# Second attention: the additive mask written into the score banks by ScalarE instead of added by identity products on TensorE

**Profile.** The page is one execution under the profiler, slowest core; times in us unless marked ns, Lnnn a source line. Parts: engine busy times, 40 slices in busy tenths (PEclk is TensorE's granted clock), DMA queues, the critical chain, the costliest instruction groups (busy, mean ns, idle before and its releaser), DMA issues.

```text
span 948.8 us, 20283 instructions
## 1 busy us (share of the span) xinstructions
PE 904.1 (95%) x7332; PEld 808.2 (85%) x7332; DVE 775.3 (82%) x2108; ACT 481.4 (51%) x1019; POOL 461.0 (49%) x663
## 2 busy tenths in 40 slices
PE   6899999999899999999899999999979999999997
PEld 4889999998699999988798898898868888888885
DVE  5799999999767777756788898899878898888874
ACT  2454434343588888886443343344444444444442
POOL 2223433433476666645223333333157777777762
PEclk9799999999999999999999999999999999999999
DMA  9120000000000000001000000000000000000000
GB/s 339 51 102 2 2 2 1 2 2 1 1 2 1 1 1 1 2 1 54 1 2 2 2 2 2 1 2 2 1 1 1 23 23 23 1 23 23 23 23 22
DMA packets 6371, 18.32 MB, mean 19 GB/s; under 512 B 896, under 2 KB 3072, under 8 KB 5760
## 3 DMA queue, kind: packets, MB, share of 16 engines
q1 hardware_dynamic: 5552, 16.52, 4.6%
q10 hardware_dynamic: 720, 0.50, 0.2%
HBM read 12.83 MB, written 4.19 MB: 18 GB/s over the span
## 4 chain that ended last, share of the span: by engine, by line
PE 74%; ACT 9%; DVE 7%; POOL 6%; issue 3%; DMA 1%; SPq 0%; POOLq 0%; DVEq 0%; ACTq 0%
PE a_psO L1156 15%; PE s_psY L1374 9%; PE s_psH L1363 9%; PE f_psGU L1779 7%; PE a_psQ L1118 6%; PE a_psT L1145 6%; PE a_psS L1097 6%; PE f_psY L1771 5%; ACT a_qTs L1050 4%; ACT a_prob L1043 3%; PE a_psQ L1106 2%; POOL f_hval L1636 2%; POOL f_hres L1642 2%; PE a_psS L1090 2%; PE a_psY L1106 2%
## 5 line engine op out<-in xcount | busy, mean ns | idle before, releaser
L1156 PE MATMUL a_psO<-vblk,a_prob 128*128 128x51 f32 (+1 forms) x1280 | 150.4, 273 | 0.0
L1156 PEld LDWEIGHTS a_psO<-vblk,a_prob 128*128 128x128 f32 x1280 | 150.1, 194 | 0.0
L1779 PE MATMUL f_psGU<-late_wgu,f_xTs 128*128 128x512 f32 (+1 forms) x576 | 140.0, 387 | 3.1 <-ACT f_silu L1717 3.1
L896 DVE TENSOR_REDUCE a_mx<-a_psS 128x4 f32<-128x308 f32 x256 | 115.3, 471 | 26.1 <-PE a_psS L1097 23.4
L1031 ACT COPY a_xTs<-a_psQ 128x256 f32<-128x256 f32 x64 | 23.8, 372 | 208.0 <-PE a_psQ L1106 208.0
L1043 ACT ACTIVATE a_prob<-a_psT 128x512 f32<-128x512 f32 (+1 forms) x192 | 101.1, 527 | 39.0 <-PE a_psT L1145 38.2
L1779 PEld LDWEIGHTS f_psGU<-late_wgu,f_xTs 128*128 128x128 f32 x576 | 103.1, 190 | 17.6 <-DVE f_xTs L1512 3.4
L1145 PE MATMUL a_psT<-ident,a_shifted 128*128 128x128 f32 x640 | 106.1, 280 | 9.9 <-ACT a_prob L1043 6.7
L904 DVE TENSOR_TENSOR a_shifted<-a_psS,a_mx 128x308 f32<-128x308 f32 x256 | 114.8, 469 | 0.0
L1374 PEld LDWEIGHTS s_psY<-e_w,s_hid 128*128 128x128 f32 x768 | 100.0, 188 | 10.1 <-POOL s_hid L1294 4.9
L1000 POOL TENSOR_TENSOR a_rstd<-a_mv,expo 128x1 f32<-128x1 f32 x64 | 15.1, 237 | 189.1 <-DVE a_mv L932 189.1
(11 more groups left out here) (175 smaller groups left out, 1823.1 us busy)
## 6 DMA issues: line engine op xcount, KB each, us to landing
out_x<-x SPq DMA_DIRECT2D x7, 512.0 KB, 2.6
x<-in_x SPq DMA_DIRECT2D x3, 1024.0 KB, 13.5
w<-in_w SPq DMA_DIRECT2D x1, 2304.0 KB, 9.1
w<-in_w SPq DMA_DIRECT2D x2, 1024.0 KB, 18.2
a_mask<-in_mask SPq DMA_DIRECT2D x4, 308.0 KB, 3.8
wat<-in_att SPq DMA_DIRECT2D x1, 1024.0 KB, 21.3
x<-in_x SPq DMA_DIRECT2D x1, 768.0 KB, 9.5
wat<-in_att SPq DMA_DIRECT2D x2, 256.0 KB, 5.2
```

The lines of the kernel that those rows point to most:

```text
L896: nc.vector.tensor_reduce(mx[:, u, j * BH:(j + 1) * BH], psS[j][:, 0:BH * KV].rearrange("p (h k) -> p h k", k=KV), AX.X, ALU.max).then_inc ...
L1156: mm = nc.tensor.matmul(psO[:, CH[c] * VW:(CH[c] + n) * VW], prob[:, u, c * P:(c + 1) * P], vblk[:, t // R, c * NJ * VW:(c * NJ + n) * VW] ...
L1779: mm = nc.tensor.matmul(psGU[:, n0:n1], xTs[:, u, a, k * P:(k + 1) * P], wgu[:, b, k, n0:n1], start=(n == 0), stop=(n == len(TERMS) - 1))
```

**Starting point.**

| what | us |
|---|---|
| time before, median of 3 runs (lowest to highest) | 953.28 (951.37 to 955.21) |
| profiled execution, its own time | 950.62 |
| its span | 948.8 |
| busy in the span: TensorE (PE), VectorE, ScalarE, GpSimd | 904.1, 775.3, 481.4, 461.0 |
| mask products (L1090) on TensorE: count, first and last start | 128, 445.8 to 672.8 |
| first attention, stretch 150 to 200 (50 us): PE, VectorE, ScalarE busy | 49.57, 47.93, 21.39 |
| second attention, stretch 560 to 610: PE, VectorE, ScalarE busy | 49.60, 44.34, 19.14 |
| second attention, stretch 610 to 660: PE, VectorE, ScalarE busy | 49.60, 46.33, 19.18 |

**Reference program.**

```python
scores = jnp.einsum('bhqd,bhkd->bhqk', q, k) / jnp.sqrt(jnp.float32(HD))
scores = jnp.where(mask[:, None, :, :] == 0, jnp.float32(-1e+20), scores)
attn = jax.nn.softmax(scores, axis=-1)
vals = jnp.einsum('bhqk,bhkd->bhqd', attn, v)
vals = vals.transpose(0, 2, 1, 3).reshape(b, nq, D)
return vals @ W_o + b_o
```

**Patch.** For every tile but the first of the second attention, ScalarE copies the mask into each score bank as soon as VectorE has read that bank for the tile before. It does so for two banks after the second of its three exponentials and for two after the third. TensorE waits for these four copies in place of the four reads, and starts with the score products. Tile 0 keeps the identity products.

```diff
         if l:
-            self.mb_set = sm("mb_set")
+            self.mb_set, self.seeded = sm("mb_set"), sm("seeded")
...
+        def mask_seeds(t, j0, j1):
+
+            if t % R == 0 and j0 == 0:
+                wait(act, self.mb_set, t // R + 1)
+            for j in range(j0, j1):
+                wait(act, self.shifted_ready, NB * (t - 1) + j + 1)
+                nc.scalar.copy(self.psS[j][:, 0:BH * KV].rearrange("p (h k) -> p h k", k=KV),
+                               self.mb[:, t * KV:(t + 1) * KV].unsqueeze(1).broadcast_to([P, BH, KV])
+                               ).then_inc(self.seeded, 1)
...
             if valid(i - 1):
                 exponents(i - 1, v, 1)
+            if l and i >= 0 and valid(i + 1):
+                mask_seeds(i + 1, 0, 2)
+            if valid(i - 1):
                 exponents(i - 1, v, 2)
+            if l and i >= 0 and valid(i + 1):
+                mask_seeds(i + 1, 2, NB)
...
-            if l and t % R == 0:
-                pe.wait_ge(self.mb_set, t // R + 1)
-            wait(pe, self.shifted_ready, NB * t)
-            if l:
+            if l and t > 0:
+                wait(pe, self.seeded, NB * t)
+            else:
+                wait(pe, self.shifted_ready, NB * t)
+            if l and t == 0:
+                pe.wait_ge(self.mb_set, 1)
                 for j in range(NB):
                     nc.tensor.matmul(psS[j][:, 0:BH * KV].rearrange("p (h k) -> p h k", k=KV), identb[:],
```

**Predicted.** TensorE was taken to bound the second attention, with VectorE the next limit. From 953.3 us, 16.4 us came off for mask products over 31 tiles and 2 us were added back for lost gain: 939 us, range 934 to 945 us.

**Effect.** The kernel now needs 1.6% less time.

| | before | after |
|---|---|---|
| median (lowest to highest), us | 952.33 (949.35 to 955.21), 4 runs | 937.72 (936.96 to 939.05), 4 runs |
| span of the profiled execution, us | 948.8 | 936.3 |
| PE / VectorE / ScalarE busy, us | 904.1 / 775.3 / 481.4 | 892.5 / 774.5 / 521.2 |

The ratio is 0.9842, with a 95% interval of 0.9811 to 0.9873: 14.6 us of the medians, 12.5 us of the two profiled spans.

The account below looks back on a forecast made before the run.

Parts of the forecast that it names:

- What bounds the stage: Second attention: TensorE sets the pace, busy 49.60 of 50 us; its mask products take 0.53 to 0.55 of 7.15 us per tile.
- Pricing the removal by the twin stage: Second attention: without mask products its period falls to the first attention's 6.62 us, worth 0.53 us per tile, 16.4 us over 31.
- ScalarE has room: Second attention: four added copies of 0.42 us, 1.7 us per tile, fit on ScalarE, which is busy 2.7 us per tile.
- The seeds: Mask copies in the score banks, second attention: last ends at about 6.1 us, 0.5 us before score products due at 6.6.
- the way to the slower side: Second attention: copies of 0.8 us would release the scores, ending 1.1 us late, giving 970 us; slower by over 0.5%: 0.05.
- VectorE as the next limit: Second attention: VectorE is busy 6.34 us per tile, and 6.63 us in the last stretch, already the new period.
- The 2 us taken off: Second attention: part of the gain lost to VectorE in the last stretch and at the start, where TensorE idles more; 2 us.
- The early part: Start of the second attention: part of the gain is lost where TensorE idles more, within the 2 us taken off.

**Why the prediction was right.**

**What bounds the stage: right.** The prediction said that TensorE sets the pace of the second attention and that the four mask products are 0.53 us of every tile's 7.15 us. With the products gone the period is 6.62 us, in 21 tiles in a row. The main cause of the 14.6 us is this removal. With the mask left out altogether, so that the products are gone and nothing stands in for them, the kernel took 934.38 us and, measured again beside the changed kernel, 937.79 against 938.69 us. With products and copies both in place it took 952.87 us, beside 952.47 for the kernel before. From tile 3 to tile 31 the traces agree to 0.1 us: 186.04 us with copies and no products, 186.07 with neither, 200.42 with both, 200.41 with products alone. The removal gives the gain there, and the copies cost nothing.

**Pricing the removal by the twin stage: right.** The first attention runs the same pipeline without a mask and had 6.62 us per tile before the change. The second now has the same to 0.01 us. That period, which agrees with the 0.53 us of the chain of waits, was a better price than the products' own busy time in the profile (22.6 us for 128, that is 0.71 us for four).

**ScalarE has room: right, the details rough.** A copy was put at 0.42 us; its record shows 0.439 us, and two in a row take 0.78 us. The seeds were to land 0.5 us early; they end 0.94 us before the scores start. Counted from the start of the tile's score products, the last copy ends at 606.33 - 600.72 = 5.6 us, where 6.1 was foreseen. Part of the difference is that copies in a row take 0.39 us each. The larger part is a step that did not come true: the third exponential was to come 0.3 us later, as two copies go ahead of it. They run while it waits for its transposes anyway. It starts 605.26 - 604.75 = 0.51 us after those begin, where it was 606.18 - 605.71 = 0.47 before. With every copy made twice the slack is overspent: the period rose by 1.01 us at full clock, the copies entered the chain of waits, and the time was 985.44 us. So the way to the slower side that the prediction named exists, at copies twice as long as they are. It had put the period at 7.7 us for copies of 0.8 us, and it was 7.63 with two of 0.39 us; its 970 us were 15 too few, as the granted clock also fell to half in twelve of the 28 steps after tile 3, which took 18.0 us more.

**VectorE as the next limit: right in place, a little too dear.** The 2 us taken off were to be lost to it late in the stage and to idle time of TensorE early. Five late tiles take 6.72 to 6.82 us, a loss of 0.8 us, and in three of them the chain of waits is VectorE alone. With the mask left out the same five tiles take 6.73 to 6.83 us. The early part was wrong: where the clock stayed full, in the kernel without the mask, the steps to tiles 1, 2 and 3 gained 0.55, 0.53 and 0.55 us, all that there was to gain.

**What the prediction did not have: the clock.** In the profiled execution of the changed kernel 3.1 us more were lost, as the granted clock was half from 463.4 to 470.2 us: the steps to tiles 2 and 3 took 9.69 and 7.46 us, where they take 7.44 and 6.62 at full clock without the mask. The change is not needed for such a stretch. With products for tiles 1 and 2 and copies only from tile 3 on, the clock was half from 465.5 to 475.7 us, and the first copy started at 476.0. Whether the copies make it more frequent is not shown: all four traces with copies from tile 1 on have it there, the three of the kernel before and of the one without the mask do not.

So the 14.6 us met the prediction's 31 x 0.53 - 2 = 14.4 us partly by luck. The mechanism without the clock gives 16.7 - 0.8 = 15.9 us; the allowance of 2 us covered a loss to VectorE of 0.8 us, a loss to early idle time that did not come, and part of the cost of a stretch at half clock that it did not name.

**What to carry to other kernels.**

When one stage of a kernel is the twin of another without the operation in question, the difference of the two periods is the price of removing that operation, as far as the next limit is the same in both (here VectorE, with extra work in five late tiles, took 0.8 us of it). Work moved to an engine with room is free as long as it ends before its buffer is due: look for the gap in which that engine waits anyway, and read how much earlier than its reader it ends (here 0.94 us; twice the work cost 1.01 us a tile and the clock with it). Before a difference of 3 us is put down to the kernel, compare the granted clock of the two executions, and the steps of the stage one by one: here the 28 steps from tile 3 on agreed to 0.1 us in sum, and the difference lay in the two steps before, at half clock in the one execution.

**What the runs showed of the hardware.**

- After the same busy time either clock was granted. TensorE was busy for 2.94 of 4.40 us before 463.4 us in both the kernel before and the changed one, and the clock stayed full (2.4 GHz) in the one and fell to half (1.2 GHz) for 6.8 us in the other. The changed kernel's executions spread from 932.46 to 939.86 us, at mean clocks from 0.991 to 0.984. The Trainium skill, TensorE: Matmul & The Clock Gate, Part 1 on the HAM clock gate, says that the clock follows how busy TensorE has been recently, and that the number of slow products at a kernel's start varies between runs of one kernel. These runs show such a variation 460 us in as well. What decides in a given execution was not tried.
- A wait can cost more than its length. With each copy doubled, TensorE waited for the copies 29 times, up to 1.0 us before a tile's scores, and the clock fell to half in twelve of the 28 steps after tile 3; those took 9.05 to 9.21 us in place of 7.63. With single copies no step after tile 3 of this stage was at half clock. Before one of these falls TensorE had been busy for 7.47 of 8.70 us (533.0 to 541.7).
- Score products add onto data that ScalarE wrote into a PSUM bank: in tiles 1 to 31 of the changed kernel nothing but the copies puts the mask there. The Trainium skill, PSUM — Partial Sum Buffer, section on the four PSUM rules, says that only TensorE changes the bits that decide between adding and overwriting. The kernel fits that, in that tile 0 still writes all four banks with products; no run here shows the bits themselves.
